# An expert's opening tile: GpSimd's fetch moved between its weight pieces, ScalarE's copy and last piece moved

**Profile.** The page is one execution under the profiler, slowest core; times in us unless marked ns, Lnnn a source line. Parts: engine busy times, 40 slices in busy tenths (PEclk is TensorE's granted clock), DMA queues, the critical chain, the costliest instruction groups (busy, mean ns, idle before and its releaser), DMA issues.

```text
span 433.1 us, 8976 instructions
## 1 busy us (share of the span) xinstructions
PE 393.9 (91%) x2939; PEld 361.4 (83%) x2940; DVE 262.6 (61%) x530; ACT 217.4 (50%) x425; POOL 230.9 (53%) x241
## 2 busy tenths in 40 slices
PE   4699999999998768999999999999999999999980
PEld 2388888857777658999999998999999899999970
DVE  2777574436778791665765667665666766575660
ACT  3165854415343251857545658446645754654440
POOL 3283486323435052587753777845763773775331
PEclk9999999989999886999999999999999999999995
DMA  7930000000221710322341242421441141102110
GB/s 223 357 148 2 2 0 2 2 0 2 101 93 66 267 74 25 117 96 103 124 159 37 114 134 50 191 89 46 122 146 44 66 184 49 31 25 62 33 43 19
DMA packets 13729, 37.31 MB, mean 86 GB/s; under 512 B 2572, under 2 KB 8079, under 8 KB 11664
## 3 DMA queue, kind: packets, MB, share of 16 engines
q1 hardware_dynamic: 9648, 26.90, 17.4%
q0 software_dynamic: 4064, 10.20, 8.1%
HBM read 28.53 MB, written 9.60 MB: 88 GB/s over the span
## 4 chain that ended last, share of the span: by engine, by line
PE 76%; DVE 9%; ACT 6%; issue 4%; DMA 1%; POOL 1%; DVEq 1%; SPq 0%; POOLq 0%; ACTq 0%
PE bank L716 20%; PE bank L717 19%; PE bank L718 19%; PE bank L721 8%; ACT wh L661 3%; PE bank L924 2%; DVE gate L1217 2%; ACT gate L669 2%; PE bank L793 2%; PE bank L760 2%; DMA rows<-x_in_dram 1%; PE bank L915 1%; DVE bank L1230 1%; PE bank L839 1%; PE bank L791 1%
## 5 line engine op out<-in xcount | busy, mean ns | idle before, releaser
L716 PE MATMUL bank<-xe_h,wl 128*128 128x256 f32 x320 | 91.2, 285 | 2.3 <-DVE xe_l L1223 1.4
L716 PE MATMUL bank<-wh,hid_l 128*128 128x256 f32 x320 | 92.1, 288 | 0.0
L717 PE MATMUL bank<-xe_l,wh 128*128 128x256 f32 x320 | 90.5, 283 | 0.0
L718 PE MATMUL bank<-xe_h,wh 128*128 128x256 f32 x320 | 90.5, 283 | 0.0
L718 PE MATMUL bank<-wh,hid_h 128*128 128x256 f32 x320 | 90.5, 283 | 0.0
L717 PE MATMUL bank<-wl,hid_h 128*128 128x256 f32 x320 | 90.5, 283 | 0.0
L669 ACT ACTIVATE gate<-bank 128x512 f32<-128x512 f32 x80 | 47.6, 595 | 78.0 <-PE bank L718 78.0
L1230 DVE SCALAR_TENSOR_TENSOR bank<-bank,gate 128x512 f32<-128x512 f32 x80 | 55.9, 699 | 43.5 <-ACT gate L669 43.2
L389 POOL TENSOR_TENSOR wl<-wraw,wh 128x1024 fp32r<-128x1024 f32 x28 | 67.0, 2422 | 1.1 <-ACT wh L661 0.8
L716 PEld LDWEIGHTS bank<-xe_h,wl 128*128 128x128 f32 x320 | 61.3, 192 | 3.3 <-DVE xe_l L1223 1.6
L718 PEld LDWEIGHTS bank<-xe_h,wh 128*128 128x128 f32 x320 | 61.3, 192 | 0.0
(11 more groups left out here) (188 smaller groups left out, 727.1 us busy)
## 6 DMA issues: line engine op xcount, KB each, us to landing
wraw<-fc_dram SPq DMA_DIRECT2D x8, 1024.0 KB, 4.8
wraw<-proj_dram SPq DMA_DIRECT2D x8, 1024.0 KB, 4.9
x_rows<-rows SPq DMA_DIRECT2D x4, 1064.0 KB, 4.1
rows<-x_in_dram SPq DMA_DIRECT2D x8, 512.0 KB, 7.4
fetched<-x_rows,id_in POOLq DMA_INDIRECT x42, 2.9
out_dram<-gate,id_out POOLq DMA_INDIRECT x40
place_s<-place_dram SPq DMA_DIRECT2D x1, 264.0 KB, 6.4
w_gate_s<-w_gate_dram SPq DMA_DIRECT2D x1, 256.0 KB, 6.2
```

The lines of the kernel that those rows point to most:

```text
L716: pe.matmul(dst, lhs[1], rhs[0], start=start, stop=False)
L717: pe.matmul(dst, lhs[0], rhs[1], start=False, stop=False)
L718: return pe.matmul(dst, lhs[0], rhs[0], start=False, stop=stop)
```

**Old kernel.**

| | before |
|---|---|
| time, median of 3 runs | 434.11 us (433.39 to 435.22) |
| profiled execution, its own time | 434.78 us |
| its span | 433.1 us, mean granted TensorE clock 0.968 |
| TensorE matmul busy | 393.9 us (91%) |
| VectorE busy | 262.6 us (61%) |
| ScalarE busy | 217.4 us (50%) |
| GpSimd busy | 230.9 us (53%) |
| chain that ended last | PE 76%, DVE 9%, ACT 6%, issue 4%, DMA 1%, POOL 1% |

**Computes.**

```python
def _L0_ffn_ref(x, router_w, expert_fc, expert_proj):
    logits = jnp.einsum('btd,ed->bte', x, router_w)
    probs = jax.nn.softmax(logits, axis=-1)
    mask = jax.nn.one_hot(jnp.argmax(probs, axis=-1), E, dtype=x.dtype)
    h = jnp.einsum('btd,edh->ebth', x, expert_fc)        # D=256 -> HD=1024
    h = jnp.square(jax.nn.relu(h))
    out_e = jnp.einsum('ebth,edh->ebtd', h, expert_proj) # HD=1024 -> D=256
    return jnp.einsum('ebtd,bte->btd', out_e, mask)
x = x + _L0_attn_ref(_layernorm(x), ...)
x = x + _L0_ffn_ref(_layernorm(x), ...)
```

**Patch.** In an expert's first tile GpSimd makes one low piece ahead of the fetch, and three after it, where it made two and two. ScalarE copies the fetched rows ahead of the fourth relu instead of after the fourth square, and casts the fourth high piece at the tile's end instead of ahead of the fourth relu. Other tiles are as before.

```diff
             def run_expert(par, e):
 
                 first, end = expert_tiles(e)
-                for k in range(PIECES // 2):
-                    low_weights(1 - par, e + 1, k)
+                low_weights(1 - par, e + 1, 0)
                 ahead(first)
-                for k in range(PIECES // 2, PIECES):
+                for k in range(1, PIECES):
                     low_weights(1 - par, e + 1, k)
                 behind(first)
...
                 for n in range(HP):
-                    if split:
+                    if split and n < HP - 1:
                         high_weights(*split, n)
+                    if split and n == HP - 1:
+                        act.wait_ge(s_res, t + 1)
+                        keep(t + 1)
                     relu(n)
                     square(n)
-                act.wait_ge(s_res, t + 1)
-                keep(t + 1)
+                if not split:
+                    act.wait_ge(s_res, t + 1)
+                    keep(t + 1)
                 high_x(t + 1)
+                if split:
+                    high_weights(*split, HP - 1)
```

**After the run.** New time over old: 0.9872, so faster.

The changed kernel takes 429.16 us (median of 6 runs, 428.14 to 430.47), the kernel before, run beside it, 434.03 us (433.39 to 435.57). The ratio is 0.9872, 95% interval 0.9844 to 0.9900: faster by 1.0 to 1.6%.

A forecast was written before the change was run, and what follows sets the result against it. TensorE was taken to bound the experts' part; 4.2 us of waits plus 1.3 of slower transposes, 5.5 us, come off 434.1, with a small rest of the wait left: 428.9 us, range 427.8 to 431.5.

The forecast's parts named there:

- That the piece holds the pair: Opening tile: VectorE's two TENSOR_SCALARs, 1.39 us against 0.73 in the next, seem held until GpSimd's second low piece ends.
- The sum: TensorE's transposes of the next tile's rows, six opening tiles: 4.2 us of waits plus 1.3 of slower transposes go, 5.5 us.
- The second term: Four transposes in an opening tile take 0.66 us against 0.44 in the next; 6 x 0.22 = 1.3 us goes.
- That the three later pieces would hold the next tile's pair without cost: Tile after an opening: pieces reach about 254.3, the pair at about 253.4 may be held some 0.9 us, absorbed.
- The slack of 1.6 us: Tile after an opening: TensorE's transposes come about 1.6 us after the pair's end, so a hold should be absorbed.
- forecast to end 0.3 us ahead of TensorE: Opening tile: the pair takes 0.73 us and ends near 243.7, ahead of TensorE's arrival at about 244.0.
- The way to a slower kernel that the prediction named: Later pieces or delayed store hold VectorE 1.2 us beyond slack in seven tiles: 8.4 us back, about 437 us; slower 0.03.
- ScalarE's part was put down as off TensorE's path: Opening tile: the earlier copy of the rows and the later fourth high piece lie off TensorE's path.
- the earlier fetch: Opening tile, GpSimd: the fetch starts at about 243.8 instead of 245.04 and ends 3.3 later.

**Why the prediction came out right.**

The main cause of the measured gain: in an expert's opening tile GpSimd's second low piece ran beside VectorE's normalising pair (the two TENSOR_SCALARs that write the next tile's rows) and held it until the piece ended, and TensorE's transposes stood behind that pair. In six opening tiles this was 4.2 us of waits, and the transposes counted 0.66 instead of 0.44 us in the chain that ended last. With the piece behind the fetch the pair takes 0.73 us there, where it took 1.39 to 1.89, the waits are gone from the trace, and the kernel takes 429.16 us (forecast 428.9) instead of 434.03.

Point by point:

- That the piece holds the pair was read ahead of the runs from the overlap of two timelines alone. It is shown now: with that piece cut to 64 columns and nothing reordered, the kernel took 429.45 us and the pair 0.73. With ScalarE's part alone, the piece still there, it took 434.16 and the pair 1.40. The Trainium skill, page "SBUF — State Buffer", section "Who interferes with whom", says that VectorE's copies, casts and TENSOR_SCALARs between SBUF operands can, in their two-port modes, take a port pair that GpSimd uses as well, as an exclusive lock, and that the later of the two blocks for the whole of the other's instruction. The traces agree: a held pair ended 0.47 to 0.49 us behind the piece in every kernel with a hold, and VectorE's operations with one operand in PSUM took their 0.69 to 0.70 us beside a running piece as without one. Whether it is that mode of the operation was not tried.
- The sum, 4.2 us of waits and 6 x 0.22 = 1.3 us of slower transposes, made 5.5. From the second group of transposes to the last the profiled executions differ by 234.50 - 229.04 = 5.46 us; the medians of the runs differ by 4.9. The second term has the right size under a wrong name. On the timeline the four transposes take 0.66 us behind a wait and 0.61 without one, so they are hardly slower. The rest of the 0.22 is that without a wait the first transpose starts 0.16 us before the matmul ahead of it ends (243.05 against 242.93 + 0.28).
- That the three later pieces would hold the next tile's pair without cost was right, and it was the narrow point. The pair there takes 1.26 us, a hold of 0.53 where some 0.9 was forecast. The slack of 1.6 us was read too large: it ran to the place of the transposes in the chain, and TensorE needs the pair by the weight load ahead of them. Up to there it was 1.31 us in the kernel before (254.28 + 0.73 to 256.32), and 0.78 is left in the changed kernel.
- In the opening tile the pair was forecast to end 0.3 us ahead of TensorE; it ends 0.10 us ahead of the first transpose. The wait is gone there with little to spare.
- The way to a slower kernel that the prediction named, the later pieces or the store behind them holding VectorE beyond the slack, showed itself in part in a variant: with GpSimd's new order and ScalarE as before the kernel took 431.62 us. Seven groups of transposes waited for the pair, five of them in the tile after an opening, where it took up to 2.37 us. In the changed kernel the late store does make VectorE's residual add wait, 17.5 us over seven tiles, but TensorE does not wait for that.
- One step was too short: ScalarE's part was put down as off TensorE's path. For the waits of the kernel before that holds, since by itself it brought nothing (434.16 us). But it carries about half of the gain together with GpSimd's part (429.16 against 431.62 us). The fetch waits for ScalarE's copy, and the three pieces wait for the fetch. With the copy late, the fetch started 2.06 us after the start of the pair and the pieces ended at 255.5, into the next tile's pair; with it early, the fetch started 0.96 us after. The prediction took the earlier fetch for given but did not say that ScalarE's part was what made it so. The cast at the end adds a little: left ahead of the fourth relu, with the copy early, the kernel took 429.98 us and TensorE's last projection of an opening tile started right behind the late square, 0.13 us per tile. The 0.8 us between the medians, 429.98 and 429.16, is within their spread.

**What to carry to other kernels.**

When an instruction takes longer in one stage than in the next with the same shape, lay the other engines' timelines beside it: one that always ends the same short time before it is the suspect, and shortening it at that place alone proves it. A piece of work that is moved away from such a meeting goes somewhere else, so look up what it meets there and how much slack that has; here the same three pieces left the kernel at 429.16 us or at 431.62 by whether they started 1 us sooner or later. Measure slack up to the first thing that needs the result, here a weight load, and not to the matmul behind it. A change on one engine can be worth nothing alone and half of the gain together with a change on another: measure each alone and both.

**What the runs showed of the hardware.**

A hold is not a slowdown by a share. VectorE's pair on 128x256 took 0.73 us when free, and 1.26, 1.40 or 2.35 us according to how long the GpSimd piece beside it still had to run; each time it ended 0.48 or 0.49 us after the piece. The profile counts the hold as busy time of VectorE and not as a wait: with GpSimd's new order alone the longest single TENSOR_SCALAR took 2.05 us against a median of 0.41. GpSimd, whose piece had started first each time, showed no such loss: its three pieces took 7.14 us in the changed kernel and 7.13 with the longer hold, 2.4 each as elsewhere.

GpSimd's indirect store can lengthen the pair too. In three tiles of the kernel before the store's first instruction began 0.46 to 0.51 us ahead of the pair, and the pair took 0.94 to 0.99 us; where it began 0.05 us ahead (254.23 against 254.28), the pair took 0.73. No run was made on this, and TensorE did not wait there.
